# TensorE multiplies the unit matrix into idle PSUM banks in the lulls of the first stage, and that stage is ordered by other durations

## The edit

The scheduler's durations are other numbers, above all for TensorE, and so are the weights of its ranks. Where TensorE's list would leave it idle for more than 0.35 us by these durations, and a bank is free, the scheduler now puts an entry `warm` into the list: as many matmuls of a bf16 unit matrix by 256 bf16 columns as fill 70% of that time at 0.12 us each. Nothing reads what they write.

```diff
--- before.py
+++ after.py
@@ -111,28 +111,28 @@
 
 
 
-RAT = [("PE", 1.5), ("DVE", 0.3), ("ACT", 0.4), ("PE", 0.35), ("ACT", 0.3), ("PE", 0.5), ("ACT", 1.7), ("DVE", 3.4),
+RAT = [("PE", 1.35), ("DVE", 0.3), ("ACT", 0.4), ("PE", 0.25), ("ACT", 0.3), ("PE", 0.5), ("ACT", 1.7), ("DVE", 3.4),
        ("ACT", 0.85), ("POOL", 2.3), ("POOL", 2.0), ("DVE", 4.7)]
 WORK = {
-    "fq": [("PE", 3.5), ("ACT", 1.0), ("POOL", 7.1)],
-    "fc": [("PE", 9.0), ("ACT", 0.3), ("POOL", 11.3)],
-    "front": [("DVE", 1.65), ("ACT", 0.5), ("DVE", 0.9), ("ACT", 1.25), ("PE", 2.0), ("ACT", 1.05), ("PE", 1.65),
-              ("ACT", 1.1), ("DVE", 1.8), ("ACT", 0.55), ("DVE", 2.6), ("PE", 1.5), ("ACT", 1.0), ("PE", 2.9),
-              ("DVE", 4.6), ("PE", 2.0), ("ACT", 1.2)],
+    "fq": [("PE", 2.8), ("ACT", 1.0), ("POOL", 7.1)],
+    "fc": [("PE", 7.7), ("ACT", 0.3), ("POOL", 11.3)],
+    "front": [("DVE", 1.65), ("ACT", 0.5), ("DVE", 0.9), ("ACT", 1.25), ("PE", 1.1), ("ACT", 1.05), ("PE", 1.95),
+              ("ACT", 1.1), ("DVE", 1.8), ("ACT", 0.55), ("DVE", 2.6), ("PE", 0.85), ("ACT", 1.0), ("PE", 2.75),
+              ("DVE", 4.6), ("PE", 1.1), ("ACT", 1.2)],
     "turnmax": [("PE", 0.35), ("DVE", 0.42)],
     "out": [("ACT", 0.4)],
-    "row": [("PE", 1.0), ("DVE", 0.7), ("PE", 0.5), ("ACT", 0.4)],
-    "back": RAT + [("PE", 2.0), ("DVE", 1.25), ("PE", 1.6), ("ACT", 0.65), ("DVE", 1.3), ("ACT", 0.55), ("DVE", 3.5),
-                   ("PE", 0.95), ("ACT", 0.6)],
-    "mlp": [("PE", 1.6), ("ACT", 0.45), ("DVE", 0.45)],
-    "finish": [("PE", 4.6)] + RAT[1:] + [("SP", 2.0), ("POOL", 2.45), ("DVE", 1.8), ("ACT", 0.55), ("DVE", 2.0)],
+    "row": [("PE", 0.6), ("DVE", 0.7), ("PE", 0.35), ("ACT", 0.4)],
+    "back": RAT + [("PE", 1.1), ("DVE", 1.25), ("PE", 1.95), ("ACT", 0.65), ("DVE", 1.3), ("ACT", 0.55), ("DVE", 3.5),
+                   ("PE", 0.6), ("ACT", 0.6)],
+    "mlp": [("PE", 1.85), ("ACT", 0.45), ("DVE", 0.45)],
+    "finish": [("PE", 5.25)] + RAT[1:] + [("SP", 2.0), ("POOL", 2.45), ("DVE", 1.8), ("ACT", 0.55), ("DVE", 2.0)],
     "measure": [("SP", 1.8), ("POOL", 1.37), ("ACT", 0.85)],
     "x": [("SP", 2.0)],
     "diag": [("DVE", 4.0)],
     "raw": [("SP", 2.0), ("POOL", 2.5), ("ACT", 1.05)],
     "coef": [("DVE", 0.6), ("PE", 0.3), ("DVE", 0.25)],
     "prep": [("DVE", 1.6), ("ACT", 1.05), ("DVE", 1.5)],
-    "norm": [("ACT", 1.25), ("PE", 1.6), ("ACT", 1.05), ("DVE", 1.25)],
+    "norm": [("ACT", 1.25), ("PE", 1.1), ("ACT", 1.05), ("DVE", 1.25)],
     "early": [("PE", 1.4)] * 4,
 }
 LANDING, HOP, TABLE = 2.5, 0.12, 1.3
@@ -152,17 +152,24 @@
 EARLY_BANK = (4, 6, 0)
 EARLY = len(EARLY_BANK)
 
+WARM_GAP, WARM_SHARE, WARM_ONE = 0.35, 0.7, 0.12
+
 TURNED = {("front", 4): ("front", 6), ("back", 12): ("back", 14)}
 
 
 def engine_and_time(key):
     stage, t, part = key
+    if stage == "warm":
+        return "PE", part * WARM_ONE
     if stage in ("fill", "use", "weigh"):
         kind = SEQ_UNITS[t][0]
         cols = sum(piece[2] for piece in pieces(t))
         if stage == "use":
             return ("DVE", 0.2 + 4 * cols / 960) if kind == "S" else ("ACT", 0.15 + 4 * cols * 0.00085)
-        return "PE", 0.1 + cols / 256 + (0.6 if stage == "fill" else 0.2)
+        if stage == "weigh":
+            return "PE", 0.1 + 0.53 * cols / 256
+        masked = len(pieces(t)) if kind == "S" else sum(piece[0] * P >= GROUPS[SEQ_UNITS[t][1]][1] * HQ for piece in pieces(t))
+        return "PE", 0.1 + 0.71 * cols / 256 + 0.36 * masked
     return WORK[stage][part]
 
 
@@ -328,7 +335,7 @@
     owner = [None] * 8
     turned, table = None, "exp"
     sets, set_of, set_had = [None] * 2, {}, {}
-    ready = {key for key in nodes if not left[key]}
+    ready, lulls = {key for key in nodes if not left[key]}, 0
 
     def freed(n):
 
@@ -369,6 +376,15 @@
                 best = (rank, key, start, us, engine, got)
         rank, key, start, us, engine, got = best
         stage, t, part = key
+        if engine == "PE" and start - free_at["PE"] > WARM_GAP:
+            idle = [n for n in range(8) if n not in got and freed(n) is not None and freed(n) < free_at["PE"]]
+            if idle:
+                warm = ("warm", lulls, int((start - free_at["PE"]) * WARM_SHARE / WARM_ONE))
+                n, lulls = idle[-1], lulls + 1
+                banks[warm], had[warm], deps[warm] = (n,), [owner[n][0]] if owner[n] else [], []
+                owner[n] = (warm, warm)
+                done[warm] = free_at["PE"] + engine_and_time(warm)[1]
+                order.append(("PE",) + warm)
         if engine == "ACT" and (stage, part) != ("measure", 2):
             table = "silu" if stage == "mlp" else "exp"
         if got:
@@ -403,15 +419,15 @@
             if not left[x]:
                 ready.add(x)
         order.append((engine,) + key)
-    assert len(order) == len(nodes)
+    assert len(order) == len(nodes) + lulls
     return order, banks, had, turned_had, set_of, set_had, [who[0] for who in owner]
 
 
 
 
-MEASURE_WEIGHT, PULL = 1.993, 0.00768
-FIRST = {"mlp": 0.3, "fq": -1.6, "raw": -0.9, "weigh": -0.7, "x": 0.5, "prep": -0.2, "coef": 0.5, "early": -1.1, "row": 0.7,
-         "out": -0.3, "fc": -0.1, "diag": -0.6}
+MEASURE_WEIGHT, PULL = 1.773, 0.00607
+FIRST = {"mlp": 0.4, "raw": -2.1, "weigh": -0.9, "out": -0.3, "diag": -1.3, "prep": 2.2,
+         "fc": -0.3, "coef": 4.4, "early": -0.5, "fq": 3.6, "turnmax": -0.0}
 
 NAMES = ("w1", "w3", "w2")
 GROUP = 2
@@ -954,6 +970,10 @@
                         pe.wait_ge(n_lo, TPB)
                         banks_free(pe, "early", t, 0)
                     gate(t, 0, range(2 * part, 2 * part + 2))
+                elif stage == "warm":
+                    banks_free(pe, "warm", t, part)
+                    for n in range(part):
+                        pe.matmul(bank_of("warm", t, part)[:, 0:2 * P], identb[:, :], ident[:, :].bitcast(BF16), start=True, stop=True)
             for g in range(JT // GROUP):
                 if g == 0:
                     pe.wait_ge(n_lo, TILES)
```

## The computation

```python
def weight(w, base):                    # w1, w3: 3584 x 1024; w2: 1024 x 3584
    d = w - base
    return base + mean(abs(d)) * sign(d)

def xattn(h):
    a = rat_read(h, 3 outputs)          # per channel mix of 4, layernorm over 256
    q, k, v = rope(a0 @ Wq), rope(a1 @ Wk), a2 @ Wv      # 16 heads of 16, causal
    h = rat_write(h, softmax(q k / 4) v)
    g, u = rat_read(h, 2 outputs)
    return rat_write(h, silu(g @ ctx0) * (u @ ctx1))     # inner width 1024

x = x + xattn(layernorm(x))
n = layernorm(x)
return x + (silu(n @ W1.T) * (n @ W3.T)) @ W2.T          # W = weight(w, base)
```

## The kernel as it stood

| what | before |
|---|---|
| time, median of 3 (us) | 1472.32 (1463.64 to 1474.13) |
| the profiled execution's own time (us) | 1476.49 |
| its span (us) | 1474.6 |
| TensorE busy | 1314.4 us, 89%, 6622 matmuls |
| VectorE busy | 897.6 us, 61% |
| ScalarE busy | 545.9 us, 37% |
| GpSimd busy | 554.7 us, 38% |
| DMA, mean over the span | 134 GB/s |
| steps of the mean's stream, DMA from issue to landing, median | 4.2 us (`part_base`, x168) |

### Its profile

One profiled execution on the slowest core, in us unless ns is written; L12 is line 12 of the kernel. 1 busy time (PEld: TensorE's weight loads), 2 busy tenths in 40 slices (PEclk: granted clock), 3 DMA queues, 4 the chain that ended last, 5 costly groups with the idle time before them and its releaser, 6 DMA issues.

```text
span 1474.6 us, 17448 instructions
## 1 busy us (share of the span) xinstructions
PE 1314.4 (89%) x6622; PEld 1034.7 (70%) x6622; DVE 897.6 (61%) x1172; ACT 545.9 (37%) x988; POOL 554.7 (38%) x346
## 2 busy tenths in 40 slices
PE   4887778788656769999999999999999999999998
PEld 3865445446445547888888888888888888888887
DVE  7765676577787795654646363555646463655643
ACT  4654656655566633222222222222222222222220
POOL 3356677677687552222222222222222222222210
PEclk9877889778876889999999999999999999999999
DMA  8565767756575322223222232222222232222212
GB/s 338 177 211 168 241 217 231 228 188 212 167 234 193 107 100 86 86 94 107 86 96 105 86 112 88 86 95 105 86 98 103 86 113 88 86 96 104 86 57 114
DMA packets 78022, 197.61 MB, mean 134 GB/s; under 512 B 9314, under 2 KB 9588, under 8 KB 77428
## 3 DMA queue, kind: packets, MB, share of 16 engines
q1 hardware_dynamic: 77940, 196.50, 39.3%
HBM read 192.27 MB, written 4.19 MB: 133 GB/s over the span
## 4 chain that ended last, share of the span: by engine, by line
PE 66%; DVE 15%; DMA 5%; issue 5%; POOL 4%; ACT 4%; SPq 1%; DVEq 0%; ACTq 0%; POOLq 0%
PE pair L864 40%; PE quad L982 16%; DMA part_base<-in_mean_w 5%; POOL part_w L1595 3%; PE pair L846 2%; PE quad L846 1%; DVE raw_w L1369 1%; DVE wr_a L1360 1%; ACT part_w L1201 1%; DVE negwide L1308 1%; PE pair L737 1%; DVE wr_a L1345 1%; ACT prob L1047 1%; PE quad L809 1%; DVE yn L1253 1%
## 5 line engine op out<-in xcount | busy, mean ns | idle before, releaser
L1556 POOL TENSOR_TENSOR raw_w<-raw_w,raw_base 128x1024 f32<-128x1024 f32 x84 | 216.8, 2581 | 666.6 <-DMA raw_base<-in_mean_w 666.5
L864 PE MATMUL pair<-xnT_hi,w_hi 128*128 128x512 f32 x880 | 342.7, 389 | 2.4 <-DVE xnT_lo L1483 2.4
L864 PE MATMUL pair<-xnT_lo,w_hi 128*128 128x512 f32 x880 | 342.5, 389 | 0.0
L864 PE MATMUL pair<-xnT_hi,w_lo 128*128 128x512 f32 x880 | 342.4, 389 | 0.0
L1595 POOL TENSOR_TENSOR part_w<-part_w,part_base 128x512 f32<-128x512 f32 x168 | 231.1, 1381 | 142.3 <-DMA part_base<-in_mean_w 141.3
L1516 DVE TENSOR_TENSOR hf<-sgf,pair 128x512 f32<-128x512 f32 x56 | 38.5, 687 | 282.1 <-PE pair L864 282.1
L1109 ACT ACTIVATE w_hi<-raw_w 128x1024 fp32r<-128x1024 f32 x84 | 88.9, 1058 | 321.0 <-DVE raw_w L1369 321.0
L864 PEld LDWEIGHTS pair<-xnT_hi,w_hi 128*128 128x128 f32 x880 | 165.2, 188 | 37.3 <-DVE xnT_lo L1483 2.6
L864 PEld LDWEIGHTS pair<-xnT_lo,w_hi 128*128 128x128 f32 x880 | 165.2, 188 | 34.2
L864 PEld LDWEIGHTS pair<-xnT_hi,w_lo 128*128 128x128 f32 x880 | 165.2, 188 | 34.1
L982 PE MATMUL quad<-w_hi,h_hi 128*128 128x512 f32 x448 | 175.4, 392 | 10.1 <-DVE hid L1496 10.1
(11 more groups left out here) (227 smaller groups left out, 1613.3 us busy)
## 6 DMA issues: line engine op xcount, KB each, us to landing
part_w<-in_w SPq DMA_DIRECT2D x168, 256.0 KB, 3.0
part_base<-in_mean_w SPq DMA_DIRECT2D x168, 256.0 KB, 4.2
raw_w<-in_w SPq DMA_DIRECT2D x84, 512.0 KB, 3.7
raw_base<-in_mean_w SPq DMA_DIRECT2D x84, 512.0 KB, 4.6
qk_xa<-in_x SPq DMA_DIRECT2D x8, 512.0 KB, 4.5
out<-work SPq DMA_DIRECT2D x8, 512.0 KB, 2.6
inner<-in_x SPq DMA_DIRECT2D x4, 512.0 KB, 10.5
ctxw<-in_ctx SPq DMA_DIRECT2D x1, 2048.0 KB, 19.5
```

The source lines that it names most:

```text
L864: a = pe.matmul(banks[gate_bank(u, b)], ww[:, k, :], xx[:, k, :], start=k == 0 and n == 0, stop=k == KF - 1 and n == 2)
L1556: pool.tensor_tensor(w[:, :], w[:, :], base[:, :], ALU.subtract).then_inc(f_diff, 1)
```

## A guess before measuring

It put about 10% of the chain, 147 us, on TensorE in the first stage, the rest there on VectorE, the stream's transfers, GpSimd and ScalarE. Terms: -19 + 5 + 4 - 10 = -20 us, so 1452 us, range 1428 to 1472.

## On the chip

About level: a run takes 0.44% less time than it did.

The changed kernel takes 1464.66 us, median of 20 runs (1454.19 to 1472.46), against 1471.99 us for the kernel before, median of 20 runs in the same session. The ratio is 0.9956, with a 95% interval of 0.9940 to 0.9972: faster, by 6.5 us of 1472, a third of what was forecast. The profiled execution has a span of 1462.7 us.

A forecast was written before the change was run, and what follows sets the result against it.

The forecast's parts named there:

- 5 where the stream for the mean ends last: First stage, 195 to 255 us: chain mostly transfers and subtractions, which no TensorE clock shortens; 5 us off the gain.
- within 1%: Whole kernel: time within 1% of the kernel before, chance 0.33; faster by over 1% had 0.60, slower 0.07.
- The second stage stays as it is: After 550 us: TensorE 98% busy with the clock granted in full, so the stage keeps its 925 us.
- Filling lulls brings the clock back: First 550 us: clock is lower where TensorE is less busy, so filling lulls raises it from 0.83 to 0.95.
- The new order is worth 10 us: Reordering by more consistent durations: 10 us gained, called the least certain term.
- The clock is worth 19 us, 10 after the deductions: First stage: clock 0.95 in place of 0.83 takes 19 us off, less 5 for the stream and 4 for unit-matrix work.
- the prediction's own product: First stage: TensorE's 147 us of the chain times (1 - 0.83/0.95), 19 us off.
- What of the stream binds: Chain from 195 to 255 us: 56.5% the stream's transfers, 20.7% its subtractions; the subtraction waits 141 us for transfers in all.
- The unit-matrix work costs 4 us: First stage: unit-matrix work still running when a real operand arrives, since lulls fall elsewhere on the chip; 4 us lost.
- the feared outcome: First stage: stream bounds most of it, and unit-matrix work delays real matmuls by the clock's return; about 1475 us.

## Afterwards

### Why the prediction was wrong

The forecast was 1452 us, a gain of 20 us: 19 from the clock, less 5 where the stream for the mean ends last, less 4 for unit-matrix work in the way, and 10 more from the new order. The kernel took 1464.66 us against 1471.99, a gain of 6.5 us by the ratio. It fell inside the range of 1428 to 1472 us, but the gain was a third of the forecast, and "within 1%", which came, had a chance of 0.33.

The main cause: the gain is all the clock's, and the other half of the forecast, 10 us for the new order, came to nothing. With the new order but none of the unit-matrix matmuls the kernel took 1474.5 us against 1474.83, at a clock of 0.83; with the matmuls in the old order it took 1468.28 us, ratio 0.9957, as fast by ratio as the whole change (0.9956). And the clock gave little because in the first stage TensorE is seldom the engine that ends last: by its pieces, the chain of waits of the kernel before lies on TensorE for about 135 of the first 550 us.

**The second stage stays as it is.** It held: from the first matmul with w2 to the last both kernels take about 883 us, and the clock from 550 us on is 1.00.

**Filling lulls brings the clock back.** It held in kind: 0.83 to 0.92 over the first 550 us (0.95 was forecast), and back to 0.83 when only the 620 unit-matrix matmuls were taken out. The Trainium skill, page "TensorE: Matmul & The Clock Gate", section "Part 1: The HAM clock gate (the "warmup" mystery)", says that the hardware sets the clock by how busy TensorE has been recently. These traces agree: 82.1 us of matmuls that nothing reads raised it.

**The new order is worth 10 us.** This is the step that failed. With the new order alone the ratio to the kernel before was 1.0 within 0.2%, 3 us. And the old order with 342 unit-matrix matmuls in its lulls gave all of what the whole change gives. No row stood behind the 10 us. Why better durations gave nothing wasn't isolated.

**The clock is worth 19 us, 10 after the deductions.** The net was measured at about 6.5 us: 0.9956 with the matmuls against 1.0 without. That is below the forecast and, at these intervals, not clear of it. The clock that came was 0.92 and not 0.95; with it the prediction's own product is 147 x (1 - 0.83/0.92) = 14 us, and 5 us after its two deductions, an estimate near the 6.5. So the sum of these terms holds, which doesn't show that each of them does. The clock shortens an engine that mostly isn't last: with the matmuls the needed TensorE work of the first 550 us fell from 408.0 to 372.9 busy us, 35 us, and 6.5 us of it reached the end.

The stream for the mean is 168 subtractions on GpSimd and as many sums on ScalarE, in the same fixed lists as the rest. With half the columns of every step left out, the same unit-matrix matmuls were worth 14.2 us (1413.59 against 1427.81 us), about twice as much, and the kernel without them gained 47 us. The clock's worth thus depends on the stream. When the stream ends and when the second stage opens (start of the last sum, and of the first matmul with w2, in us, from one profile each) goes together ("half the bytes": only the loads are halved, and GpSimd and ScalarE do all of their work):

| kernel | last sum | w2's first | distance |
|---|---|---|---|
| before | 502.7 | 586.7 | 84.0 |
| new order alone | 503.6 | 581.2 | 77.6 |
| after | 499.7 | 575.3 | 75.6 |
| half the bytes, without the matmuls | 493.7 | 570.9 | 77.2 |
| half the bytes, with them | 485.3 | 562.6 | 77.3 |
| half the stream, without the matmuls | 457.3 | 536.8 | 79.5 |
| half the stream, with them | 441.7 | 519.9 | 78.2 |

In the new order the second stage opens 76 to 80 us behind the stream's last sum, while that sum moves by 62 us. Of what the matmuls took off the opening of the second stage, 5.9 us with the full stream and 16.9 us with half of it, 3.9 and 15.6 us were there already when the stream ended.

**What of the stream binds.** The prediction took it for the transfers first and the subtractions second, because the chain from 195 to 255 us was 56.5% transfers and 20.7% subtractions. The sizes came out the other way round. With half the bytes of each step loaded and all of its engine work kept, the changed kernel took 1453.05 us, 13 us less by the ratios (0.9956 to 0.9866); with half the engine work left out too it took 1413.59 us, 41 us less again (0.9866 to 0.959). A part of this may be VectorE. It adds two operands in SBUF at each write of a tile's residual (the line `wr_a<-wr_a,wr_out`). In the kernel after (shortest, median and longest in ns):

```profile
L1380 DVE TENSOR_TENSOR wr_a<-wr_a,wr_out x16: 958/1904/1911, 177.4 to 528.6; 128x768 f32<-128x768 f32 x16
```

and in the changed kernel with half the stream:

```profile
L1380 DVE TENSOR_TENSOR wr_a<-wr_a,wr_out x16: 957/960/1374, 162.0 to 473.2; 128x768 f32<-128x768 f32 x16
```

The same instruction takes 958 ns or 1904 ns, and the median goes from the one to the other when each subtraction on GpSimd is halved. The timeline of the kernel after (start, duration, engine) shows both beside the stream's subtraction:

```profile
177.40 0.96 DVE L1380 TENSOR_TENSOR wr_a<-wr_a,wr_out 128x768 f32<-128x768 f32 x1
177.40 4.02 POOL L1615 TENSOR_TENSOR part_w<-part_w,part_base 128x512 f32<-128x512 f32 x2 [0.85 <-DMA part_base<-in_mean_w]
178.39 1.91 DVE L1382 TENSOR_TENSOR hid<-hid,wr_a 128x768 f32<-128x768 f32 x1
```

Two subtractions, whose median is 1.27 us each, spread over 4.02 us, and the second VectorE addition takes twice its shortest 957 ns. The Trainium skill, page "SBUF — State Buffer", section "Who interferes with whom", says that a VectorE instruction with two SBUF inputs contends with a GpSimd instruction that reads SBUF, and that the ports the two share are an exclusive lock; the durations agree with it. By the means of the four 768-wide instructions of such a write (1303, 1472, 1602 and 1511 ns after; 1168, 1307, 1137 and 1208 ns with half the stream) half of the stream costs VectorE 1.07 us a write, 17 us over the 16 writes. How much of the 41 us that is, was not isolated.

**The unit-matrix work costs 4 us.** Not isolated. It does stand in the chain of waits of the kernel after, in pieces such as these (start, duration; L976 is their line):

```profile
16.26 3.15 PE quad L976 x22
41.16 0.87 PE pair L976 x8
59.61 1.07 PE pair L976 x5
170.89 0.85 PE pair L976 x5
434.95 2.29 PE pair L976 x21
```

All such pieces add up to 9.4 us, a rough upper bound on what they delay here, and to 19.4 us in the kernel with them and half the stream, where TensorE is 77% of the chain. So the feared outcome, a delay that eats the whole return, didn't come: without them the kernel was slower at either size of the stream.

### What to carry to other kernels

A lull filler is worth what TensorE's clock is worth on the path that ends last, not what it saves in TensorE's busy time: here 35 busy us became 6.5 us. Before crediting a gain to a re-tuned static order, look for a row that shows what it removes; without one, its term is zero with an error on both sides. In an interlocked schedule the name that the chain of waits gives a stretch says who came last by a little, so price a suspect by halving it alone, since here the transfers, 56.5% of the chain in a stretch, gave 9 to 13 us when their bytes were halved everywhere, and halving the engine work behind them as well about 40 more.

### What the runs showed that was not expected

- The chain can change its owner and the time stay: with the new order alone the chain's transfers and subtractions in the first 550 us are 13.0% and 4.7%, against 14.4% and 8.1% before, at a ratio of 1.0.
- A subtraction stream on GpSimd that the chain hardly named (0% GpSimd on the page's chain with half the bytes and the unit-matrix matmuls) still gave 41 us when it and its sums on ScalarE were halved.
- 342 and 620 unit-matrix matmuls, at clocks of 0.88 and 0.92, gave the same ratio, 0.9957 and 0.9956, if under different orders.
